# Row transforms of the last layer's spectrum moved into the third layer's tile loop, on rows not yet normalised

## The diff under test

The row transforms are taken from `xres` as it stands after `update2`, without normalising. They are part of the third layer's tile loop: TensorE transposes the tile before (`TURN_LAG` 1) and multiplies the one before that (`DFT_LAG` 2) after each `conv`; both copies out of PSUM are ScalarE's, three and four tiles behind. Two PSUM banks per step take the place of four. Since the transform is linear, the spectrum is scaled by `grstd` afterwards, and the shift, `H * W * gshift`, is added to its first mode alone. VectorE's `take_half` for tiles 1 to 15 goes into loop steps 17 to 31; the first tile and the two extra rows follow after the group norm. Windows and weight split of the last layer come after that, and GpSimd's second transform no longer waits for the spectrum. Some weight tiles of the first layer share one SBUF tensor now, which the last layer's transform reuses.

```diff
         low_ps = bank[2:4]
+        row_t, row_ps = out_buf, bank[6:8]
+        dft_ps = [b[:, 0:C] for b in bank[0:2]]
+        gvar_ps = work0[:, 1:2]
...
-            def tile2(t, p, seen, left):
-                conv(t, p, 2).then_inc(S["conv2_ready"], 1)
-            tiles(tile2)
-            group_norm(3)
             def turn_rows(t):
-                k = t % SPECTRUM_RING
-                if t < OWN:
-                    pe.wait_ge(S["g3_upper"], t + 1)
-                else:
-                    pe.wait_ge(S["g3_lower"], t - OWN + 1)
-                if t >= SPECTRUM_RING:
-                    pe.wait_ge(S["rowt_ready"], t - SPECTRUM_RING + 1)
+                pe.wait_ge(S["x2_upd"], t + 1)
+                if t >= 2:
+                    pe.wait_ge(S["rowt_ready"], t - 1)
                 for r in range(ROWS):
-                    m = pe.transpose(bank[k][:, W * r:W * (r + 1)], g_norm[k][:, W * r:W * (r + 1)], ident)
+                    m = pe.transpose(row_ps[t % 2][:, W * r:W * (r + 1)],
+                                     xres[:, W * (1 + ROWS * t + r):W * (2 + ROWS * t + r)], ident)
                 m.then_inc(S["rowt_ps"], 1)
             def dft_rows(t):
-                k = t % SPECTRUM_RING
                 pe.wait_ge(S["rowt_ready"], t + 1)
-                if t >= SPECTRUM_RING:
-                    pe.wait_ge(S["dftw_ready"], t - SPECTRUM_RING + 1)
+                if t >= 2:
+                    pe.wait_ge(S["dftw_ready"], t - 1)
                 for r in range(ROWS):
-                    m = mm(bank[4 + k][32 * r:32 * (r + 1), 0:C], fw, row_t[k][:, W * r:W * (r + 1)])
+                    m = mm(dft_ps[t % 2][32 * r:32 * (r + 1), :], fw, row_t[t % 2][:, W * r:W * (r + 1)])
                 m.then_inc(S["dftw_ps"], 1)
-            for t in range(TILES + DFT_LAG):
-                if t < TILES:
-                    turn_rows(t)
+            for t in range(TILES):
+                conv(t, t % 2, 2).then_inc(S["conv2_ready"], 1)
+                if t >= TURN_LAG:
+                    turn_rows(t - TURN_LAG)
                 if t >= DFT_LAG:
                     dft_rows(t - DFT_LAG)
+            turn_rows(TILES - 1)
+            dft_rows(TILES - 2)
+            dft_rows(TILES - 1)
+            pe.wait_ge(S["dftw_ready"], TILES - 1)
+            group_norm(3)
+            pe.wait_ge(S["grstd_ready"], 4)
             pe.wait_ge(S["dftt_ready"], 16 * TILES)
             for fy in range(MODES):
                 mm(work0[:, 32 * fy:32 * (fy + 1)], dft_wt[:, 2 * fy, :], fh[:, 0:32], stop=False)
...
+            def copy_turned(t):
+                act.wait_ge(S["rowt_ps"], t + 1)
+                if t >= 2:
+                    act.wait_ge(S["dftw_ps"], t - 1)
+                act.activation(row_t[t % 2], row_ps[t % 2][:, :], ACT.Copy).then_inc(S["rowt_ready"], 1)
+            def keep_rows(t):
+                act.wait_ge(S["dftw_ps"], t + 1)
+                act.activation(dft_w[:, t, :], dft_ps[t % 2], ACT.Copy).then_inc(S["dftw_ready"], 1)
             def tile2(t, p, seen, left):
                 if seen == 2:
                     copy_m2(t - 2, 2)
                 high_products(t, p, 2)
+                if t >= TURNED_LAG:
+                    copy_turned(t - TURNED_LAG)
+                if t >= KEEP_LAG:
+                    keep_rows(t - KEEP_LAG)
                 if left == 2:
                     window2(t + 2, p)
                 if t == W3_AT:
                     act.wait_ge(S["w_split"], 1)
                     act.activation(w_half[1], w3, ACT.Copy, scale=0.5).then_inc(S["w_halved"], 1)
             tiles(tile2)
-            for t in range(TILES - 2, TILES):
-                copy_m2(t, 2)
-            group_norm(3)
+            copy_m2(TILES - 2, 2)
+            copy_turned(TILES - 3)
+            keep_rows(TILES - 4)
+            copy_m2(TILES - 1, 2)
+            copy_turned(TILES - 2)
+            keep_rows(TILES - 3)
             act.wait_ge(S["w_mixed"], 6)
             round_weights(w_parts[1])
...
-            def normalise_tile(t):
-                k = t % SPECTRUM_RING
-                if t == OWN:
-                    act.wait_ge(S["gshift_ready"], 4)
-                act.wait_ge(S["rowt_ps"], t - SPECTRUM_RING + 1)
-                act.activation(g_norm[k], px(t), ACT.Identity, scale=grstd, bias=gshift).then_inc(S["g3_lower"], 1)
-            def copy_turned(t):
-                k = t % SPECTRUM_RING
-                act.wait_ge(S["rowt_ps"], t + 1)
-                if t >= SPECTRUM_RING:
-                    act.wait_ge(S["dftw_ps"], t - SPECTRUM_RING + 1)
-                act.activation(row_t[k], bank[k][:, :], ACT.Copy).then_inc(S["rowt_ready"], 1)
-            for t in range(TILES):
-                if OWN <= t + NORM_LEAD < TILES:
-                    normalise_tile(t + NORM_LEAD)
-                copy_turned(t)
+            copy_turned(TILES - 1)
+            keep_rows(TILES - 2)
+            keep_rows(TILES - 1)
+            group_norm(3)
             for p in range(2):
                 high_products(p, p, 3)
...
                 transform(t, p, 2)
             tiles(tile2)
-            pool.wait_ge(S["dftw_ps"], TILES)
+            pool.wait_ge(S["v_low2"], TILES)
             transform(0, 0, 3)
-            pool.wait_ge(S["spec_ps"], 1)
             transform(1, 1, 3)
...
+            def take_half(j, rows=ROWS):
+                lo, hi, own = W * ROWS * j, W * (ROWS * j + rows), OWN * T
+                dve.copy_predicated(xres[:, lo:hi], lower_half.bitcast(mybir.dt.int32).broadcast_to([C, hi - lo]),
+                                    xres[:, own + lo:own + hi]).then_inc(S["own_rows"], 1)
+            dve.wait_ge(S["late_in"], LATE)
             def tile2(t, p, seen, left):
                 if left:
                     low_products(t + 1, 1 - p, 2)
@@ -1347,48 +1350,25 @@
                 if seen:
                     stats2(t - 1)
                 update2(t, p)
+                if t > OWN:
+                    dve.wait_ge(S["x2_upd"], t + 1)
+                    dve.wait_ge(S["rowt_ps"], t - OWN + 1)
+                    take_half(t - OWN)
             tiles(tile2)
             stats2(TILES - 1)
...
             group_norm(3)
             pad_rows()
-            def normalise_tile(t):
-                k = t % SPECTRUM_RING
-                if t >= SPECTRUM_RING:
-                    dve.wait_ge(S["rowt_ps"], t - SPECTRUM_RING + 1)
-                normalise(g_norm[k], px(t)).then_inc(S["g3_upper"], 1)
-            def keep_rows(t):
-                dve.wait_ge(S["dftw_ps"], t + 1)
-                dve.tensor_copy(dft_w[:, t, :], bank[4 + t % SPECTRUM_RING][:, 0:C]).then_inc(S["dftw_ready"], 1)
-            def take_half(lo, hi):
-                own = OWN * T
-                dve.copy_predicated(xres[:, lo:hi], lower_half.bitcast(mybir.dt.int32).broadcast_to([C, hi - lo]),
-                                    xres[:, own + lo:own + hi]).then_inc(S["own_rows"], 1)
-            dve.wait_ge(S["late_in"], LATE)
-            for t in range(TILES + KEEP_LAG):
-                if t < OWN:
-                    normalise_tile(t)
-                if t >= KEEP_LAG:
-                    keep_rows(t - KEEP_LAG)
-                if OWN <= t < 2 * OWN:
-                    if t == OWN:
-                        dve.wait_ge(S["g3_upper"], OWN)
-                    take_half(T * (t - OWN), T * (t - OWN + 1))
-                if t == OWN // 2:
-                    split_weights(1)
-                if t in WINDOW_AT:
-                    dve.wait_ge(S["own_rows"], t - OWN + 1)
-                    window(WINDOW_AT.index(t), WINDOW_AT.index(t), "win3")
-            dve.wait_ge(S["g3_lower"], 1)
+            dve.wait_ge(S["rowt_ps"], TILES)
+            take_half(0)
+            dve.tensor_scalar(dc_shift, gshift, float(H * W), None, ALU.mult).then_inc(S["dc_ready"], 1)
             dve.wait_ge(S["own_rows"], OWN)
-            take_half(OWN * T, OWN * T + 2 * W)
+            take_half(OWN, 2)
             dve.wait_ge(S["own_rows"], OWN + 1)
+            for t in range(2):
+                window(t, t, "win3")
+            split_weights(1)
             low_products(0, 0, 3)
             dve.wait_ge(S["v_ready3"], 3)
             window(2, 0, "win3")
@@ -1404,7 +1384,10 @@
                 dve.tensor_tensor(dst, dst, rot_tmp, ALU.add).then_inc(S["xt_ready"], 1)
             dve.wait_ge(S["spec_ps"], 1)
-            dve.tensor_copy(x_tap[:, 0, :], work0[:, :]).then_inc(S["xt_ready"], 1)
+            dve.wait_ge(S["dc_ready"], 1)
+            dve.tensor_scalar(x_tap[:, 0, 1:T], work0[:, 1:T], grstd, None, ALU.mult)
+            dve.scalar_tensor_tensor(out=x_tap[:, 0, 0:1], in0=work0[:, 0:1], scalar=grstd, in1=dc_shift,
+                                     op0=ALU.mult, op1=ALU.add).then_inc(S["xt_ready"], 1)
             for k in range(1, TAPS):
                 axis, of = (1, k - 1) if k % 3 else (0, k - 3)
...
```

More of the change, by code:

```diff
@@ L48 @@
 MODES = 16
-RING, SPECTRUM_RING = 2, 4
+RING = 2
 BC_BANKS = 4
```

(21 more changed lines are left out.)

## The program it belongs to

```python
# x: (4, 128, 128, 128) float32; four layers, each x = x + f(group_norm(x))
x = x + L0(gn(x))        # a state-space scan over 16384 tokens (most of the time)
x = x + L1(gn(x))        # a convolution with kernels computed per pixel
x = x + L2(gn(x))        # a 3x3 convolution, times a gate per channel
x = x + L3(gn(x))

def L3(x, weight, conv_bias, bias):
    conv_out = conv3x3(x, weight) + conv_bias
    x_fft = fftn(x, axes=(2, 3))[..., :16, :16]      # 16 x 16 low modes
    k_fft = fftn(w_pad, axes=(2, 3))[..., :16, :16]
    out_fft = einsum('bcxy,kcxy->bkxy', x_fft, k_fft)
    return ifftn(out_fft, s=(H, W)).real + conv_out + bias[0]

def gn(v, G=32, eps=1e-5):       # mean and variance over 4 channels and all pixels
    return (v - m) / sqrt(var + eps)
```

## Where the time went without the edit

| what | us |
|---|---|
| time, median of 3 runs | 2535.51 |
| lowest and highest of the 3 | 2501.16, 2575.49 |
| the profiled execution's own time | 2499.57 |
| its span, slowest core | 2497.8 |
| VectorE busy | 2264.6 (91%) |
| TensorE matmul busy | 1813.9 (73%) |
| ScalarE busy | 1399.1 (56%) |
| GpSimd busy | 2112.0 (85%) |

### One profiled run, no edit

How to read it: one execution, slowest core, us unless ns; L and a number is a source line. 1 busy time by engine, 2 the same in 40 slices (tenths; PEclk the granted TensorE clock), 3 DMA queues, 4 the chain that set the end, 5 groups by cost and what they waited for, 6 DMA issues and landing times.

```text
span 2497.8 us, 23899 instructions; the slowest of 8 cores (2491.3 to 2497.8 us)
## 1 busy us (share of the span) xinstructions
PE 1813.9 (73%) x6962; PEld 819.0 (33%) x6962; DVE 2264.6 (91%) x2298; ACT 1399.1 (56%) x2307; POOL 2112.0 (85%) x684
## 2 busy tenths in 40 slices
PE   1676677666677666676766677766488998788888
PEld 0222222222222222222222222222144554787577
DVE  3499999999999999999999999999969999899578
ACT  0566666766666666667666667666422221543522
POOL 1499999999999999999999999999948998665056
PEclk9788888888888888888888888888689999899789
DMA  5566666566666566666566666566410000000101
GB/s 158 93 106 119 104 117 111 93 102 121 104 112 117 93 99 121 107 111 117 95 97 119 109 108 121 96 97 115 74 48 1 0 1 0 1 1 1 35 22 47
DMA packets 123251, 205.75 MB, mean 82 GB/s; under 512 B 23792, under 2 KB 28912, under 8 KB 121968
## 3 DMA queue, kind: packets, MB, share of 16 engines
q1 hardware_dynamic: 120288, 202.72, 47.5%
q10 hardware_dynamic: 2832, 1.49, 0.3%
HBM read 13.29 MB, written 4.19 MB: 7 GB/s over the span
## 4 chain that ended last, share of the span: by engine, by line
POOL 37%; issue 16%; PE 15%; DVE 15%; DMA 7%; ACT 6%; SPq 3%; ACTq 1%; POOLq 0%; DVEq 0%
POOL arena L1006 18%; PE bank L425 15%; POOL arena L1016 7%; DMA arena<-arena 6%; POOL over L1025 5%; DVE v_part L1307 3%; SPq L366 3%; POOL arena L997 3%; DVE arena L1178 3%; POOL over L1028 3%; DVE arena L1170 2%; ACT bank L733 2%; POOL over L1031 1%; DVE arena L1317 1%; ACT L738 1%
## 5 line engine op out<-in xcount | busy, mean ns | idle before, releaser
L1170 DVE TENSOR_TENSOR_SCAN arena<-bank,state,arena 128x512 f32<-128x512 f32 x1024 | 1225.8, 1263 | 57.8 <-issue 46.2
L1006 POOL TENSOR_TENSOR arena<-arena 128x2048 f32<-128x2048 f32 x256 | 1154.1, 4542 | 10.2 <-DMA arena<-arena 10.2
L733 ACT ACTIVATE bank<-arena,a_neg 128x512 f32<-128x512 f32 x1024 | 702.6, 690 | 542.1 <-DVE arena L1170 536.9
L425 PE MATMUL bank<-arena,w_c 128*128 128x512 f32 x704 | 405.3, 712 | 157.4 <-DVE arena L1186 155.5
L425 PE MATMUL bank<-arena,sum_sel 128*32 128x512 f32 x2048 | 315.1, 704 | 252.0 <-DVE arena L1178 248.9
L1016 POOL TENSOR_TENSOR arena<-arena 128x2048 f32<-128x2048 f32 x96 | 434.0, 4521 | 65.8 <-ACT state L722 65.8
L1178 DVE TENSOR_TENSOR arena<-arena,bank 128x2048 f32<-128x2048 f32 x160 | 362.8, 2268 | 15.7 <-PE bank L425 15.5
L425 PEld LDWEIGHTS bank<-arena,w_c 128*128 128x128 f32 x704 | 159.0, 232 | 362.7 <-DVE arena L1186 187.5
L425 PE MATMUL bank<-v_part,w_hl 128*128 128x256 f32 x1728 | 229.1, 293 | 36.3 <-DVE v_part L1307 33.8
L425 PEld LDWEIGHTS bank<-v_part,w_hl 128*128 128x128 f32 x1728 | 219.5, 199 | 52.1 <-DVE v_part L1307 41.8
L425 PE MATMUL bank<-arena,c_sel 128*128 128x512 f32 x320 | 188.7, 675 | 20.6 <-DVE arena L1178 20.6
(11 more groups left out here) (148 smaller groups left out, 2368.8 us busy)
## 6 DMA issues: line engine op xcount, KB each, us to landing
arena<-arena SPq DMA_DIRECT2D x512, 256.0 KB, 4.6
arena<-arena SPq DMA_DIRECT2D x768, 64.0 KB, 3.9
xres<-in_x SPq DMA_DIRECT2D x8, 1024.0 KB, 11.6
out<-arena SPq DMA_DIRECT2D x16, 256.0 KB, 2.0
arena<-over SPq DMA_DIRECT2D x32, 64.0 KB
arena<-in_w SPq DMA_DIRECT2D x2, 576.0 KB, 5.7
arena<-in_t_rot SPq DMA_DIRECT2D x1, 1024.0 KB, 7.4
arena<-in_conv_rows ACTq DMA_DIRECT2D x1, 512.0 KB
```

The lines of the kernel that those rows point to most:

```text
L425: return pe.matmul(dst, lhs, rhs, start=start, stop=stop)
L733: act.activation(da_ps[i % DA_BANKS][:, :], delta_rep[h][:, d, :], ACT.Exp, scale=a_neg[:, QUADS * k + d:QUADS * k + d + 1]).then_inc(S["d ...
L1006: pool.tensor_tensor(chain[q % X_BUFS], du_rep[h], b_sb[g].unsqueeze(1).broadcast_to([C, QUADS, T]), ALU.mult).then_inc(S["drive_ready"], 1)
L1170: dve.tensor_tensor_scan(x, da_ps[i % DA_BANKS][:, :], x, state[:, QUADS * k + d:QUADS * k + d + 1], ALU.mult, ALU.add).then_inc(S["scan_r ...
```

## A guess before measuring

Loop bound by TensorE at some 5.8 us per tile, then in steps 17 to 31 by VectorE at about 6.1; 2499.6 - 41.5 - 1.5 + 20, about 2478, with stretched steps 2481 us; range 2463 to 2520.

## Measured

The edit saved 1.4% of the run time.

| | before | after |
|---|---|---|
| fastest timed execution, us | 2501.16 | 2464.98 |
| profiled execution, span of the slowest core, us | 2497.8 | 2466.3 |
| ratio, 95% interval | | 0.9863 [0.9834, 0.9891] |

The kernel is 1.4% faster, some 34 us. The plain medians (2552.9 and 2467.32 us, four executions each) are no fair pair: three of the four of before were ones in which the chip ran slower, and the ratio leaves such executions out.

A forecast was written before the change was run, and what follows sets the result against it.

The forecast's parts named there:

- a stage that goes: Between last conv and column transforms: 52.9 us shrinks to 11.4 us, saving 41.5 us, with the group norm hidden behind the DMA.
- a loop that grows: Third layer's tile loop: grows by 17 times 0.5 and 15 times 0.8, about 20 us.
- a gain by GpSimd: Last layer: the second GpSimd transform, now early, gives back 1 or 2 us, entered as 1.5 us in the sum.
- an allowance: Whole kernel: some stretched steps raise the forecast from about 2478 to 2481 us.
- TensorE becomes its limit: Third layer's loop: TensorE needs 5.65 us per tile plus about 0.15 for exposed weight loads, some 5.8 against 5.28 us.
- The second half of the loop: Steps 17 to 31: take_half adds 0.73 us and may wait for GpSimd; VectorE sets about 6.1 us, 0.8 more per step.
- The column transforms keep their time: Column transforms behind the third layer: stay at 13.86 us, since TensorE's idle time just before them stays.
- The way to slower that was named: Third layer's loop: the TensorE, ScalarE and VectorE round trip locks it at 7 us per tile, adding 55 us, ending at 2512.

## Looking back

### Why the prediction was right on the stage and wrong on the loop

The forecast was 2481 us, about 19 us saved; the ratio of 0.9863 is 34 us. From the third layer's first conv to the end 37.2 us were saved, and the kernel's fastest executions take 2465 to 2468 us. The forecast added up a stage that goes (-41.5 us), a loop that grows (+20), a gain by GpSimd (-1.5) and an allowance. The first term held; the loop's was far too large.

- **Main cause, forecast rightly.** The stage of row transforms behind the third layer is gone: from the copy behind the last conv to the column transforms it took 52.87 us and takes 11.25 us, 41.6 us less (41.5 forecast). What remains is the last tile's rows and the wait for its DMA, and the group norm is hidden behind that wait. With the rows still taken raw but in a stage of their own behind the loop, this stretch took 38.2 us and the kernel was only 0.4% faster than before. So the place in the loop gives 24 to 27 us of the saving, and the raw rows alone the smaller part.
- **The step that failed: the loop grows by 20 us, 8.5 of them because TensorE becomes its limit.** It grew by 7.9 us, and almost nothing of that is TensorE's. The forecast took TensorE's rows as times that add up (4.57 + 0.66 + 0.42, and 0.15 for exposed loads, 5.8 us per tile) and so made TensorE the limit of the first 17 tiles. In the loop the groups start before the one ahead ends: from start to start they take 4.40, 0.53 and 0.36 us, 5.29 in all, and VectorE's work takes 5.28 us anyway. So the room behind each conv was 0.88 us (5.28 less 4.40), not the 0.70 us that the profile shows as TensorE's idle time. The trace of before could have told: in its row stage the two groups of a tile start 0.59 and 0.35 us apart, 0.94 us together, where the forecast put 1.23. With the row transforms left out of the loop it took 178.7 to 178.9 us on six of the eight cores, no less than the 178.35 us with them. With the transposes made twice a tile took 5.74 us, so four transposes cost 0.45 us where their row says 0.60 to 0.66. The Trainium skill, page "TensorE: Matmul & The Clock Gate", section "Step-by-step: what each phase is for", says that the drain of one matmul overlaps the fill of the next. This trace agrees: four more transposes added 0.45 us, less than the 0.60 us of a group's row.
- **The second half of the loop, right in its cause, too large in its size.** VectorE's take_half (the move of the core's own half of the image) in steps 17 to 31 was to cost 0.8 us in each of 15 steps, 12 us. It cost 7.3 us: on core 3 eleven steps took 5.91 us, 0.62 us more than the 5.29 of the others, one took 5.79, and the last ones were no longer than without it. It does wait for GpSimd, as forecast: 1.26 us instead of 0.73 us. But the low_products behind it, which makes the input of TensorE's next conv, no longer waits and falls from 2.38 to 1.74 us. The wait moved from one instruction to the next and was not added. With take_half moved behind the group norm each step took 5.29 us, the loop lost 7.3 us on most cores, and half of that came back as a wait of the last layer's first conv: 0.9844 of before instead of 0.9863, intervals that overlap.
- **The early GpSimd transform was worth 3.2 us, not 1.5.** GpSimd's second transform of the last layer no longer waits for the spectrum. Half of the gain is what was forecast: VectorE's first rotation no longer runs beside GpSimd, and ends 3.22 us after the last layer's first conv has begun instead of 4.97 (1.75 us). The other half is TensorE's clock: the next conv took 4.58 us in place of 6.06 us on seven of eight cores, with the granted clock at 1.00 instead of 0.83 in that stretch. Ahead of that conv TensorE stood idle for 1.8 to 2.0 us on these seven cores, and for 2.51 us on core 0 and on all cores of before. With that one wait put back, the stretch from the last layer's first conv to its first low_rows matmuls took 26.05 us again, its time before; without the wait it takes 22.82. The clock's half is not certain in every kernel with the early transform: with the transposes made twice seven cores had the slow conv, and with the row transforms left out all eight, at 5.84 to 6.07 us.
- **The column transforms keep their time, right.** They took 13.86 us and take 13.83. The granted clock is 0.50 in them before and after, and TensorE is idle just before them in both kernels (5.27 us before, 3.45 us after).
- **The allowance for stretched steps was not needed.** The forecast's own terms add up to 2476.6 us (2499.6 - 41.5 - 1.5 + 20) and not to the 2478 it says, so some 4.4 us stood for such steps in 2481. On core 3 no stretch grew by them; the largest growth elsewhere is core 2's loop, 180.3 us where six cores took 178.2 to 178.4. The loop's 12 us too many are the largest part of the miss.

The way to slower that was named, a loop locked at 7 us by the round of TensorE, ScalarE and VectorE, did not come about: ScalarE's copy of the transposed rows ends 3.4 us before the DFT matmuls that need it (2216.35 and 2219.72 us on core 3). Where TensorE waits in the second half, it waits for VectorE's low_products alone.

### What to carry to other kernels

A stage behind a loop that only waits for the loop's end can be put into the loop at little or no cost if each engine's room per step holds it; a linear transform allows this by putting scale and shift on its result. To see whether TensorE's room is large enough, take the distance between the starts of neighbouring groups where they stand back to back, not the sum of their durations: here 5.29 us against 5.60. Where an engine is the limit of a loop, as VectorE is here, every instruction moved into it is paid for, and the same instruction may be cheaper in a wait further on (here 3.7 to 4.5 us against 7.3).

### What the runs showed of the hardware

- Back to back, the groups of 4.57, 0.60 and 0.43 us follow each other in 5.29 us, and four transposes more of fp32 rows, 128x128 each, take 0.45 us.
- The wait of VectorE for a running GpSimd tensor_tensor fell on one instruction of the step: take_half 1.26 instead of 0.73 us, with low_products behind it at 1.74 us; without take_half low_products pays, 2.38 us. Not every instruction pays: of the three ahead of take_half, which run beside GpSimd too, two keep their time (0.75 and 0.69 us) and the update takes 0.89 instead of 0.73 us. And where GpSimd's work goes on, two in a row can pay: two pieces of VectorE's first rotation beside GpSimd took 1.87 and 1.31 us instead of 0.76 and 0.68 us.
- Putting back one wait of GpSimd moved TensorE's clock: the same 36 matmuls took 4.58 us on seven cores with its transform early and 6.06 us with it late. It is no fixed rule: in the kernel with doubled transposes, whose GpSimd transform was early too, seven of eight cores took 6.06 to 6.08 us for this conv. On those seven cores TensorE had stood idle for 2.48 to 2.51 us just before it, on the eighth, where it took 4.58 us, for 2.15 us.
